# Attention scores in row tiles of one head each, two heads at a time

### Which function is being tuned?

```python
def _L0_xattn_ref(x, xf, norm_g, norm_b, tnorm_g, tnorm_b, Wq, bq, Wk, bk, Wv, bv):
    H = 16
    ...
    hd = D // H
    xn = layer_norm(x, norm_g, norm_b)
    xfn = layer_norm(xf, tnorm_g, tnorm_b)
    q = (xn @ Wq + bq).reshape(B, T, H, hd)
    k = (xfn @ Wk + bk).reshape(B, N, H, hd)
    v = (xfn @ Wv + bv).reshape(B, N, H, hd)
    scores = jnp.einsum('bthd,bnhd->bhtn', q, k) / jnp.sqrt(jnp.float32(hd))
    w = jax.nn.softmax(scores, axis=-1)
    return jnp.einsum('bhtn,bnhd->bthd', w, v).reshape(B, T, D)

def _L0_ffn_ref(x, w_router, w1, w2):
    logits = xf @ w_router
    top_vals, top_idx = jax.lax.top_k(logits, 2)
    probs = jax.nn.softmax(top_vals, axis=-1)
    h = jnp.square(jax.nn.relu(jnp.einsum('nc,ecd->ned', xf, w1)))
    y_all = jnp.einsum('ned,edc->nec', h, w2)
    ...

x = x + jnp.tanh(g_xattn[0]) * _L0_xattn_ref(_layernorm(x), ctx_768, ...)
x = x + jnp.tanh(g_ffn[0]) * _L0_ffn_ref(_layernorm(x), ...)
```

### Which lines change?

Each head now has 32 rows of its own, of which 24 hold its queries and keys and two more the maxima. The keys have no zero blocks and one head's keys take 78 columns. A score matmul and a transposed-score matmul contract one head's 24 or 26 rows; matmuls of two heads alternate, each head in a bank of its own, and the four heads of an instruction of ScalarE or VectorE are the four that share a row group. The memory clearing of the keys is gone. The first tile's queries are projected once, split, and put in their rows by matmuls with 0/1 matrices; the second tile's go through copies as the later ones do. The keys' copies keep their number; the queries are copied in 12 pieces per tile instead of 3, a third of them by GpSimd, and the maxima in 2 pieces instead of 1.

```diff
-    QROWS = J * HD
-    QR = 3 * QROWS
-    Q_DMAS = 3
-    K_HI_DMAS, K_LO_DMAS, K_SHARED = 2 * J, J, 2
-    MR = QR + SPLITS * J
+    ROWS = J * HD
+    KEYED = 3 * HD
+    SHIFTED = KEYED + SPLITS
+    HI_DMAS, LO_DMAS = 2 * J, J
...
-        qs = sb("qs", [MR, 2, NC, GT], F32R)
-        ks = sb("ks", [MR, 2, NC, J, G * NP], F32R)
+        qs = sb("qs", [J * ROWS, 2, NC, GT], F32R)
+        ks = sb("ks", [J * ROWS, 2, NC, G * NP], F32R)
...
+        def stack_keys(eng, s, par, term, i, landing):
+
+            r = ROWS * i + HD * term
+            src = k_lo if term == 1 else k_hi
+            eng.dma_start(ks[r:r + HD, par].rearrange("p c n -> p (c n)").bitcast(F32),
+                          src[ROWS * i:ROWS * i + ROWS].rearrange("p b n -> p (b n)").bitcast(F32))\
+                .then_inc(landing[par], 16)
+
+        def stack_queries(eng, s, par, term, i, landing):
+
+            r = ROWS * i + HD * term
+            src = q_lo if term == 2 else q_hi
+            eng.dma_start(qs[r:r + HD, par].rearrange("p c t -> p (c t)").bitcast(F32),
+                          src[ROWS * i:ROWS * i + ROWS].bitcast(F32)).then_inc(landing[par], 16)
...
-                for term in (0, 2):
+                for term in (0, 2) if s > 0 else (0,):
                     for i in range(J):
-                        if s < 2 and term == 2 and i < K_SHARED:
-                            continue
-                        r = QROWS * term + HD * i
-                        sp.dma_start(ks[r:r + HD, par, :, i, :].bitcast(F32),
-                                     k_hi[QROWS * i:QROWS * i + QROWS].rearrange("p b n -> p (b n)").bitcast(F32))\
-                            .then_inc(k_stacked[par], 16)
-
-            def stack_q(s, par, a):
-
-                if a == 0:
-                    sp.wait_ge(hi_q, s - 1)
-                else:
-                    bank, n = ab(s, "q")
-                    sp.wait_ge(ab_taken[bank], n)
-                src = q_lo if a else q_hi
-                for term in ((0, 1), (2,))[a]:
-                    r = QROWS * term
-                    sp.dma_start(qs[r:r + QROWS, par].bitcast(F32), src[:, :].bitcast(F32))\
-                        .then_inc(q_stacked[par], 16)
+                        stack_keys(sp, s, par, term, i, k_stacked)
+
+            def stack_q(s, par, term):
+
+                sp.wait_ge(hi_q, s + 1)
+                for i in range(J):
+                    stack_queries(sp, s, par, term, i, q_stacked)
 
             def max_rows(s, par, j):
                 bank, n = ab(s, f"mT{j}")
                 sp.wait_ge(ab_taken[bank], n)
-                sp.dma_start(qs[QR:MR, par, :, T * j:T * j + T].bitcast(F32),
-                             mT[:, j % 2, :].bitcast(F32)).then_inc(m_in[j], 16)
+                for a in range(SPLITS):
+                    sp.dma_start(qs[KEYED + a::ROWS, par, :, T * j:T * j + T].bitcast(F32),
+                                 mT[H * a:H * a + H, j % 2, :].bitcast(F32)).then_inc(m_in[j], 16)
...
+                    if j == 0 and i > 0 and nxt:
+                        stack_q(*nxt, 1)
...
-            def project_query_rows(s):
-
-                bank, n = ab(s, "xT")
+            def first_queries():
+
+                bank, n = ab(0, "xT")
                 pe.wait_ge(ab_taken[bank], n)
-                if s == 0:
-                    pe.wait_ge(w_made, 5)
-                    for term in range(3):
-                        for c in range(NC):
-                            r = QROWS * term
-                            mm = nc.tensor.matmul(bank_s2[0][r:r + QROWS, c:c + 1],
-                                                  ident[:, :].rearrange("p (m g) -> p g m", g=NC)[:, c, :], col(BQS),
-                                                  start=True, stop=True)
-                    mm.then_inc(bias_turned, 1)
+                pe.wait_ge(w_made, 3)
+                nc.tensor.matmul(bank_y[:, :], wq[:, :], xnT[:, :], start=True, stop=True).then_inc(q_first, 1)
+
+            def select_queries():
+
+                pe.wait_ge(sel_made, SELECTORS)
+                pe.wait_ge(hi_q, 1)
                 for c in range(NC):
-                    if s > 0:
-                        pe.wait_ge(q_rows_made, NC * (s - 1) + c + 1)
-                    nc.tensor.matmul(q_banks[c][0:QR, :], wq_rows[:, c, :], xnT[:, :],
-                                     start=True, stop=True).then_inc(q_rows, 1)
+                    nc.tensor.matmul(q_banks[c][:, :], sel[:, 0, c, :], q_hi[:, :], start=True, stop=False)
+                pe.wait_ge(q_first_lo, 1)
+                for c in range(NC):
+                    nc.tensor.matmul(q_banks[c][:, :], sel[:, 1, c, :], q_lo[:, :], start=False,
+                                     stop=True).then_inc(q_selected, 1)
...
-            def scores(s, par, j, c):
-
-                if j == 0 and c == 0:
+                    pe.wait_ge(q_lo_stacked[par], q_lo_landed(s, par))
+
+            def scores(s, par, j, pair):
+
+                if j == 0 and pair == 0:
                     stacked(s, par)
-                if j == 0 and s < 2:
-                    pe.wait_ge(q_rows_made, NC * s + c + 1)
-                p, ready = claim(s, f"s1{'abcd'[c]}{j}")
-                nc.tensor.matmul(p[:, 0:J * NP].rearrange("t (i n) -> t i n", n=NP), qs[0:QR, par, c, T * j:T * j + T],
-                                 ks[0:QR, par, c, :, NP * j:NP * j + NP], start=True, stop=True).then_inc(ready, 1)
+                both = [(i, *claim(s, f"s1{'abcd'[i]}{j}")) for i in (2 * pair, 2 * pair + 1)]
+                for c in range(NC):
+                    if (s, j, pair) == (0, 0, 0):
+                        pe.wait_ge((q_kept_act, q_kept_dve)[c % 2], c // 2 + 1)
+                    for i, p, ready in both:
+                        r = ROWS * i
+                        mm = nc.tensor.matmul(p[:, NP * c:NP * c + NP], qs[r:r + KEYED, par, c, T * j:T * j + T],
+                                              ks[r:r + KEYED, par, c, NP * j:NP * j + NP], start=True, stop=True)
+                        if c == NC - 1:
+                            mm.then_inc(ready, 1)
 
             def max_turn(s, par, j):
                 pe.wait_ge(max_d, at(MAXP, G * s + j, "lo"))
-                p, ready = claim(s, f"mT{j}", True)
+                p, ready = claim(s, f"mT{j}", j in (0, 2))
                 nc.tensor.transpose(p[0:SPLITS * H, 0:T],
-                                    m_parts[:, :, :, :].rearrange("t i a c -> t (i a c)").bitcast(F32),
+                                    m_parts[:, :, :, :].rearrange("t a i c -> t (a i c)").bitcast(F32),
                                     ident[:, :]).then_inc(ready, 1)
 
-            def scoresT(s, par, j, c):
-
-                if s < 2 and (j, c) == (0, 0):
-                    pe.wait_ge(ones_in[par], 16 * J)
-                if c == 0:
-                    pe.wait_ge(m_in[j], 16 * s + 16)
-                m = NC * (G * s + j) + c
-                if m >= 2:
-                    pe.wait_ge(p_done, m - 1)
-                p = bank_s2[c % 2]
-                for i in range(J):
-                    mm = nc.tensor.matmul(p[0:N, T * i:T * i + T], ks[:, par, c, i, NP * j:NP * j + N],
-                                          qs[:, par, c, T * j:T * j + T], start=True, stop=True)
-                mm.then_inc(s2_ready, 1)
+            def scoresT(s, par, j, pair):
+
+                if s < 2 and (j, pair) == (0, 0):
+                    pe.wait_ge(ones_in[par], 16 * SPLITS)
+                if pair == 0:
+                    pe.wait_ge(m_in[j], SPLITS * (16 * s + 16))
+                m = NC * (G * s + j) + 2 * pair
+                if m > 0:
+                    pe.wait_ge(p_done, m)
+                for c in range(NC):
+                    for i in (2 * pair, 2 * pair + 1):
+                        r = ROWS * i
+                        mm = nc.tensor.matmul(bank_s2[i % 2][0:N, T * c:T * c + T],
+                                              ks[r:r + SHIFTED, par, c, NP * j:NP * j + N],
+                                              qs[r:r + SHIFTED, par, c, T * j:T * j + T], start=True, stop=True)
+                        if c == NC - 1:
+                            mm.then_inc(s2_ready, 1)
...
-                if c == NC - 1 or n == G * S - 1:
-                    pe.wait_ge(p_done, m + 1)
+                    pe.wait_ge(p_done, NC * n + NC)
                 r = T * (c // 2)
                 for i in range(J):
                     mm = nc.tensor.matmul(bank_c[VT * i:VT * i + VT, r:r + T], vs[:, par, j, NC * i + c, :],
-                                          p32[:, m % LR, T * i:T * i + T], start=(c == 0), stop=(c % 2 == 1),
+                                          p32[:, (NC * n + i) % LR, T * c:T * c + T], start=(c == 0), stop=(c % 2 == 1),
...
-                        scores(*near[2], 2)
+                        scores(*near[2], 1)
                     if near[-1] and not values_first:
                         for c in range(NC):
```

(159 more changed lines are left out.)

81 lines of the change are left out of this document (31 added, 50 removed), and 6 rows, old and new, of the table AB_USES.

### Where does the old version spend its time?

One profiled execution on the slowest core, in us unless ns is written; L12 is line 12 of the kernel. 1 busy time (PEld: TensorE's weight loads), 2 busy tenths in 40 slices (PEclk: granted clock), 3 DMA queues, 4 the chain that ended last, 5 costly groups with the idle time before them and its releaser, 6 DMA issues.

```text
span 319.7 us, 7854 instructions
## 1 busy us (share of the span) xinstructions
PE 289.9 (91%) x2837; PEld 240.7 (75%) x2837; DVE 232.7 (73%) x934; ACT 178.8 (56%) x412; POOL 105.0 (33%) x193
## 2 busy tenths in 40 slices
PE   6986989888999899998999899999999889989995
PEld 4555577567888788887888787888788778778784
DVE  7886398587869886987688768886768656645765
ACT  1521646546665666655665666566656555555473
POOL 6594406157104612371246224422402210220010
PEclk9996779979999999999999999999999999999999
DMA  3353112069346826593649563915392620080011
GB/s 72 95 152 88 37 26 56 2 120 126 110 162 120 124 77 230 105 120 93 232 75 132 110 207 74 139 30 222 106 139 49 210 102 4 6 271 26 2 35 33
DMA packets 18918, 32.92 MB, mean 103 GB/s; under 512 B 4921, under 2 KB 12058, under 8 KB 18880
## 3 DMA queue, kind: packets, MB, share of 16 engines
q1 hardware_dynamic: 12176, 23.39, 30.9%
q0 software_dynamic: 3216, 7.66, 11.0%
q10 hardware_dynamic: 3488, 1.38, 1.7%
HBM read 21.04 MB, written 2.21 MB: 73 GB/s over the span
## 4 chain that ended last, share of the span: by engine, by line
PE 39%; DMA 23%; SPq 14%; DVE 13%; issue 5%; ACT 3%; POOL 1%; DVEq 0%; POOLq 0%; ACTq 0%
DMA qs<-q_lo 17%; SPq L324 11%; PE y L592 9%; PE c L547 5%; DMA gb<-gates_scratch 4%; PE ab L503 4%; PE s L524 3%; SPq L338 2%; DVE negm L1038 2%; DVE u L1157 2%; PE ab L453 2%; PE h L585 2%; PE h L587 2%; PE h L586 2%; PE ab L570 1%
## 5 line engine op out<-in xcount | busy, mean ns | idle before, releaser
L1038 DVE TENSOR_REDUCE negm<-ab 128x4 f32<-128x308 f32 x128 | 60.6, 476 | 40.7 <-PE ab L503 39.4
L819 ACT ACTIVATE p<-s 77x512 f32<-77x512 f32 x128 | 74.5, 584 | 18.4 <-PE s L524 18.2
L524 PEld LDWEIGHTS s<-qs,ks 104*77 104x77 f32 x512 | 56.2, 153 | 13.0 <-issue 4.8
L524 PE MATMUL s<-qs,ks 104*77 104x128 f32 x512 | 61.7, 245 | 1.2 <-ACT p L819 1.2
L592 PE MATMUL y<-w2s,hs 128*128 128x128 f32 x448 | 60.4, 279 | 1.4 <-ACT hs L824 1.2
L503 PE MATMUL ab<-ks,qs 96*128 96x312 f32 x128 | 50.3, 395 | 9.4 <-DMA qs<-q_lo 5.2
L592 PEld LDWEIGHTS y<-w2s,hs 128*128 128x128 f32 x448 | 55.2, 193 | 3.5 <-ACT hs L824 2.6
L1385 POOL TENSOR_SCALAR rs<-mv 128x1 f32<-128x1 f32 x32 | 7.3, 229 | 145.5 <-DVE mv L1079 145.5
L824 ACT ACTIVATE hs<-u 128x512 f32<-128x512 f32 x56 | 34.9, 623 | 15.0 <-DVE u L1157 15.0
L1157 DVE SCALAR_TENSOR_TENSOR u<-h,gb 128x512 f32<-128x512 f32 x56 | 38.0, 678 | 4.8 <-DMA gb<-gates_scratch 3.2
L503 PEld LDWEIGHTS ab<-ks,qs 96*128 96x128 f32 x128 | 25.0, 196 | 14.0 <-issue 6.9
(11 more groups left out here) (129 smaller groups left out, 502.1 us busy)
## 6 DMA issues: line engine op xcount, KB each, us to landing
gb<-gates_scratch SPq DMA_DIRECT2D x14, 768.0 KB, 6.0
gb<-gates_scratch SPq DMA_DIRECT2D x7, 512.0 KB, 3.8
qs<-q_hi SPq DMA_DIRECT2D x12, 256.0 KB, 6.5
ks<-k_hi SPq DMA_DIRECT2D x60, 39.0 KB
x_res<-in_x_dram POOLq DMA_DIRECT2D x8, 256.0 KB, 5.2
out_dram<-y_out POOLq DMA_DIRECT2D x7, 256.0 KB, 6.4
x_sb<-in_x_dram POOLq DMA_DIRECT2D x6, 256.0 KB, 4.9
qs<-q_lo SPq DMA_DIRECT2D x6, 256.0 KB, 8.8
```

The costliest lines, as they stand in the source:

```text
L524: mm = nc.tensor.matmul(p[0:N, T * i:T * i + T], ks[:, par, c, i, NP * j:NP * j + N], qs[:, par, c, T * j:T * j + T], start=True, stop=True)
L819: nc.scalar.activation(p32[:, m % LR, :], src, ACT.Exp).then_inc(p_done, 1)
L1038: nc.vector.tensor_reduce(negm[:, :, c], bank_ab[bank][:, 0:J * NP].rearrange("t (i n) -> t i n", n=NP)[:, :, 0:N], AX.X, ALU.max, negate= ...
```

### What were the times without the change?

| What | Value |
|---|---|
| Median of three runs | 318.85 us (317.39 to 327.37) |
| The profiled execution | 321.49 us, its span 319.7 us |
| TensorE busy (matmuls) | 289.9 us, 91% of the span |
| VectorE busy | 232.7 us, 73% |
| ScalarE busy | 178.8 us, 56% |
| GpSimd busy | 105.0 us, 33% |
| Transposed scores, busy | 61.7 us, 512 matmuls |
| Scores, busy | 50.3 us, 128 matmuls |
| Waits of scores for the copy of the low queries | 5.2 us in 6 waits |

### What was expected?

TensorE was taken to set the steady pace, until VectorE's 80% binds. The terms -14 (score matmuls), +5 (copies) and +2 us summed to about -7 us: 311.5 us, range 301 to 324.

### What happened to the run time?

The kernel now needs 24.2% more time.

The changed kernel takes 400.34 us against 321.73 us before (medians of ten runs each), a ratio of 1.242 with a 95% interval of 1.233 to 1.251: slower by a quarter. Some executions of every kernel come out slower at a lower clock; ratios here are of the fast ones alone, medians of all. Its profiled execution took 397.92 us, with a span of 396.1 us.

A forecast was written before the change was run, and what follows sets the result against it.

The forecast's parts named there:

- A slot shrinks when its score matmuls shrink: Steady part: TensorE sets the pace, so a slot of about 8.35 us shrinks with its score matmuls until VectorE's 80% binds.
- Transposed scores fall to 0.6 us per slot, scores stay at 0.7 to 0.9, a gain of 0.3 to 0.6 us: Score matmuls of each slot, 1.9 us before: if row tiles overlap in pairs, 10 to 19 us gained over 32 slots.
- VectorE's latencies keep a further part of the gain: Steady part: VectorE's latencies hold back some of the gain from shorter score matmuls; no size given in that sentence.
- Copies, 3 to 6 us: Query and maxima copies on SyncE: last high copies leave at about 174 instead of 168.7 us, 0.5 to 1 us more waiting per tile.
- The start changes little: Start: fewer projections and no clearing, against a selecting step and a second tile that waits for copies; no size given.
- The rival named, at 330 us: Row tiles don't overlap (scores about 1 us, transposed 1.08), queries land 1 us later: 330 us; chance of slower 0.21.

### Why was the prediction wrong?

The forecast was a gain of 7 us, 311.5 us, within 301 to 324; the kernel takes 400.34 us. Two properties of the change cost it most, each by itself. Rows: with the score matmuls of the kernel before cut to 24 and 26 rows and nothing else changed, it took 361.65 us against 324.03. Order: with the heads taken in pairs, each pair claiming two banks at once, and all rows kept, it took 351.80 us against 321.14. Both in one kernel took 389.43 us. Between the spans of the profiled executions that is 60.5 of the 76.4 us that the whole change loses: all of the loss in the steady tiles (36.0 and 36.1 us a tile, 31.0 before), and 30.2 of the 45.5 us in the start, the time up to the first tile's finished sum.

Point by point:

- *"A slot shrinks when its score matmuls shrink."* The step that failed first is the silent one under it: durations read at full clock were carried over to matmuls of a quarter of the rows. In the kernel before with few rows, TensorE was busy for 50.62 of the 52 us from 60 us on and was granted 0.54 of its clock; with 96 and 104 rows it was busy for 47.36 us and granted 0.97. In the changed kernel the clock is at half from 30 to 91 us, and the first tile's sum comes at 163.5 us instead of 118.0; but there the rows are not the only reason, since the changed kernel with score matmuls made to take all 128 rows was granted no more than 0.54 in the same stretch, TensorE standing idle for 13 of the 61 us. The Trainium skill ("TensorE: Matmul & The Clock Gate", Part 1) lists two levels, 1.2 and 2.4 GHz, which agrees with the 0.50 and 1.00 of the records; that cutting the rows can bring the lower one shows in the pair of kernels above, though not whether it is the rows in use or the changes of tiling that come with them.
- *Transposed scores fall to 0.6 us per slot, scores stay at 0.7 to 0.9, a gain of 0.3 to 0.6 us.* The overlap that this counted on exists: with all 128 rows in the changed kernel, where there are no separate tiles, eight score matmuls took 0.99 us instead of 0.57 and eight transposed ones 0.58 instead of 0.42. The sizes were off: at full clock a slot spends 1.04 us on scores and 0.84 us on transposed ones, 1.9 us as before. The gain is nil: sixteen score matmuls, each loading 128 columns for 78 moving ones, cost more than four of 312 columns, and this eats what the transposed ones save.
- *Nothing was counted for switching.* The kernel before with few rows takes 1.9 us more per steady tile at full clock, with TensorE busy for 193.50 of 197 us; the steps into and out of row-tile matmuls are 0.07 to 0.17 us longer than in the kernel before.
- *"VectorE's latencies keep a further part of the gain", 2 us in the sum.* This is the nearest that the sum comes to the second cause, and far too small. Pairs must have two free banks at once, so TensorE waits for whatever still occupies either: 10.2 us for the bank of the projected queries and 15.7 us in four further waits of the scores, in the kernel with the order alone. A steady tile there takes 33.3 us instead of 31.0, and the first sum comes 13.9 us later. The clock also fell behind some of these waits: after two of five for the queries' bank the next eight output matmuls took 1.78 and 1.90 us instead of 1.06 to 1.11, with all rows in use.
- *Copies, 3 to 6 us.* The mechanism was right, and the size nearly so: SyncE finished the high queries 14.3 us after it began the keys (about 12 forecast, 7.0 before), and the changed kernel waits 11.6 us for them, 6.7 of it once, in front of the second tile; before it waited 5.2 us for copied queries, so 6.4 us less. With the first scores of a tile issued behind the output matmuls, the wait for the bank fell from 12.0 to 4.0 us, the wait for copies grew to 18.5 us and the time stayed at 400.08 us: the copies stand behind the bank on the same path.
- *"The start changes little."* This put at nothing what became the largest loss: the start holds 45.5 of the 76.4 us between the two spans. In the kernel before, the few rows alone add 26.0 us there, the order alone 13.9 us, both together 30.2 us. The rest, 15.3 us, falls in the stretch in which the changed kernel selects the first queries, waits 3.6 us for ScalarE ahead of them and 6.7 us for the second tile's, and does without 8 of the 74 filler matmuls that the start had before. No run took these apart, so the cause of the rest stays open.

The rival named, at 330 us, had row tiles that don't overlap and queries that land late. The tiles do overlap, though the scores still cost the 1 us that it gave them; the queries do land late; and the clock and the banks were not in it. Rows and order do not simply add: the steady part had a mean clock of 1.00 with few rows alone, 0.97 with the order alone and 0.92 with both, and its six tiles lost 11.3, 13.9 and 30.3 us. Why the two together cost more there stays open. Filler matmuls in the start raised the clock from 0.50 to 0.72 between 30 and 91 us without any gain (403.37 us); that they took the time that the clock gave is likely, not shown.

### What carries over to other kernels?

When a change makes matmuls smaller, ask what becomes of the granted clock, above all in the start, where most of it was lost here; test it by cutting the rows of the old kernel before building the new one. Count a matmul as its start-to-start step, weight load and switch included: smaller tiles that overlap may give back no more than splitting cost. An operation that claims two shared buffers at once waits for the later of both, so read who holds each of them before pairing.

### What was not expected of the hardware?

Cutting the rows of the score matmuls in the kernel before lowered the clock although TensorE was no less busy: busy 50.62 of 52 us with scores of 24 and 26 rows, the clock was 0.54; with scores of 96 and 104 rows and 47.36 us busy it was 0.97 (at half speed the same matmuls keep it busy for longer). With all rows, too, the clock fell behind some waits of 1.7 us. Two row tiles in turn, in two banks, run eight matmuls of 78 columns in 0.43 to 0.57 us where matmuls of 128 rows take 0.81 to 1.00 us: between 1.7 and 1.9 times as fast. Few-row matmuls among full ones made the step into them 0.07 and 0.17 us longer and the step out of them 0.09 us.
